# Layer norm's scale and shift on the rows instead of in the weights, in an eight-core graph network kernel

**Trace summary.** One profiled execution on the slowest core, in us unless ns is written; L12 is line 12 of the kernel. 1 busy time (PEld: TensorE's weight loads), 2 busy tenths in 40 slices (PEclk: granted clock), 3 DMA queues, 4 the chain that ended last, 5 costly groups with the idle time before them and its releaser, 6 DMA issues.

```text
span 471.1 us, 7620 instructions; the slowest of 8 cores (461.4 to 471.1 us)
## 1 busy us (share of the span) xinstructions
PE 413.0 (88%) x2822; PEld 348.6 (74%) x2822; DVE 240.4 (51%) x689; ACT 210.3 (45%) x535; POOL 165.7 (35%) x196
## 2 busy tenths in 40 slices
PE   5998779978888889799998899898999897789991
PEld 5987466957677757689776798596688766689991
DVE  3642244235424364555776646633633465877464
ACT  2334544824554454304663136584574664231221
POOL 5299823210517076323426325221112010213632
PEclk8756965999779978789998999799699899999996
DMA  7600310001301020000000000000000000000000
GB/s 213 213 1 2 90 45 24 0 24 46 112 1 46 24 59 10 0 24 1 23 24 10 14 1 1 24 2 1 1 1 0 1 1 2 1 0 1 2 22 22
DMA packets 7620, 12.82 MB, mean 27 GB/s; under 512 B 800, under 2 KB 3872, under 8 KB 7456
## 3 DMA queue, kind: packets, MB, share of 16 engines
q1 hardware_dynamic: 7584, 12.34, 8.8%
HBM read 11.29 MB, written 1.05 MB: 26 GB/s over the span
## 4 chain that ended last, share of the span: by engine, by line
PE 51%; DVE 9%; ACT 8%; issue 4%; POOL 3%; POOLq 0%; DVEq 0%
PE bank L1265 9%; PE bank L1272 8%; PE bank L1267 8%; PE bank L1459 5%; PE bank L1440 5%; PE bank L1258 3%; ACT S L810 3%; PE bank L1606 3%; ACT PT L780 2%; PE bank L1259 2%; PE bank L1260 2%; PE bank L1394 2%; DVE S L1081 2%; PE bank L1578 1%; PE bank L1551 1%
## 5 line engine op out<-in xcount | busy, mean ns | idle before, releaser
L810 ACT ACTIVATE S<-S,nmax 128x256 f32<-128x256 f32 x128 | 63.8, 499 | 53.9 <-DVE nmax L1081 53.8
L1081 DVE CUSTOM_DVE_ANT_0 S<-bank,nb 128x256 f32<-128x256 f32 x128 | 48.3, 420 | 40.3 <-PE bank L1260 40.1
L611 POOL TENSOR_TENSOR rstd<-rstd,power 128x2 f32<-128x2 f32 x20 | 15.1, 753 | 144.3 <-DVE rstd L1026 144.3
L780 ACT ACTIVATE PT<-bank 128x512 f32<-128x512 f32 x66 | 38.9, 590 | 45.4 <-PE bank L1440 37.7
L1440 PE MATMUL bank<-ident,S 128*128 128x128 f32 x256 | 50.2, 327 | 10.1 <-ACT PT L780 7.7
L1440 PEld LDWEIGHTS bank<-ident,S 128*128 128x128 f32 x256 | 33.6, 164 | 27.1 <-issue 12.0
L670 POOL TENSOR_SCALAR hh<-hf 128x512 fp32r<-128x512 f32 x31 | 20.9, 676 | 91.2 <-ACT hf L830 56.4
L1459 PE MATMUL bank<-PT,V 128*32 128x256 f32 x256 | 40.7, 447 | 10.3 <-ACT PT L780 9.6
L1265 PE MATMUL bank<-tTh,WH 128*128 128x256 f32 x176 | 49.7, 311 | 0.1
L1123 DVE TENSOR_TENSOR hl<-hf,hh 128x512 fp32r<-128x512 f32 x31 | 26.3, 850 | 45.0 <-POOL hh L670 45.0
L1267 PE MATMUL bank<-tTh,WL 128*128 128x256 f32 x176 | 47.3, 298 | 0.0
(11 more groups left out here) (256 smaller groups left out, 983.5 us busy)
## 6 DMA issues: line engine op xcount, KB each, us to landing
rc<-weights SPq DMA_DIRECT2D x22, 256.0 KB, 2.7
rowv<-rows SPq DMA_DIRECT2D x1, 1280.0 KB, 10.9
xin<-x SPq DMA_DIRECT2D x4, 256.0 KB, 2.9
adjb<-adj SPq DMA_DIRECT2D x4, 256.0 KB, 3.9
out<-res_y SPq DMA_DIRECT2D x4, 256.0 KB, 2.1
S<-weights SPq DMA_DIRECT2D x3, 256.0 KB, 5.5
hf<-weights SPq DMA_DIRECT2D x1, 512.0 KB, 11.5
res_y<-weights SPq DMA_DIRECT2D x1, 512.0 KB, 12.9
```

What stands on the lines that cost most here:

```text
L780: e.activation(dst, src, ACT.Copy).then_inc(done, 1)
L810: e.activation(S[:, h % SLOTS, r, :], S[:, h % SLOTS, r, :], ACT.Exp, bias=nmax[:, h % SLOTS, r:r + 1], scale=-1.0, accum_out=rsum[:, r, h ...
L1081: e.tensor_tensor_reduce(S[:, h % SLOTS, r, :], halved(h % 2)[:, r, :], nbias[s][a][:, r, :], 1.0, 3.3e38, ALU.add, ALU.min, nmax[:, h % S ...
```

**Old kernel.**

| | before |
|---|---|
| time, median of 3 runs | 474.15 us (472.69 to 477.92) |
| profiled execution, span of the slowest core | 471.1 us |
| spans of the 8 cores | 461.4 to 471.1 us |
| PE (TensorE) busy | 413.0 us (88%) |
| DVE (VectorE) busy | 240.4 us (51%) |
| ACT (ScalarE) busy | 210.3 us (45%) |
| POOL (GpSimd) busy | 165.7 us (35%) |
| chain that ended last | PE 51%, DVE 9%, ACT 8%, POOL 3% |
| granted TensorE clock, 10 to 20 us / 20 to 30 us | 0.57 / 0.77 |

**Reference program.**

```python
def _ln(x, g, b):
    mu = jnp.mean(x, axis=-1, keepdims=True)
    var = jnp.mean((x - mu) ** 2, axis=-1, keepdims=True)
    return (x - mu) * jax.lax.rsqrt(var + EPS) * g + b
nx = _ln(x, ln1_g, ln1_b)
q = (nx @ wq + bq)        # k and v likewise, 8 heads of 32 features
scores = q @ k.T / np.sqrt(HD) + bias      # bias: 0.1 * adj * adj, or -inf where adj == 0
out = softmax(scores) @ v
x1 = x + (out @ wo + bo)
n2 = _ln(x1, ln2_g, ln2_b)
x = x1 + gelu(n2 @ w1 + b1) @ w2 + b2
# then: masked attention of 8 heads with a layer norm, masked attention of one head with a
# layer norm, and a gated unit over neighbour sums of 4 labels with a layer norm
```

**Patch.** The norm of the first layer takes the form that the later norms have: `centre` subtracts the mean and multiplies by the scale's row, `norm` multiplies by the inverse deviation and adds the shift's row. The scales and shifts move from the columns (`cols`) to the rows (`rows`), and the two of the first norm are loaded by themselves, ahead of the first weights. `fold_first` and `fold_w1` go, and so does the multiplication of w1 by the scale on POOL. Wq, wk and wv have a semaphore each instead of one together, and each is split in one instruction of 512 columns instead of two of 256. The list of steps begins in another order: x, the norm's rows, the first weights, the columns, then the first adjacency; VectorE does its small constants after the first norm. The allocation of the program also gets `dynamic_dma_scratch_size=8192`.

```diff
 STEPS = [
-    ("gains",), ("warm", 22), ("load_x", 0, 0), ("first", "q0"), ("load_cols",), ("stats", 0, "in"), ("load_adj", 0, 0),
-    ("load_first",), ("load_x", 1, 0), ("load_second",), ("load_adj", 1, 0), ("load_ring",), ("norm", 0, "in"),
-    ("turn", 0, "in"), ("first_low", "q0"), ("first", "k0"), ("first", "v0"), ("turn_low", 0, "in"), ("first_low", "k0"),
-    ("prep_copy", 0), ("prep_bias", 0), ("prep_mask", 0), ("fold_first",), ("qk", 0, 0), ("first_low", "v0"),
+    ("warm", 22), ("load_x", 0, 0), ("load_ln",), ("load_first",), ("load_cols",), ("first", "q0"), ("stats", 0, "in"),
+    ("centre", 0, "in"), ("load_adj", 0, 0), ("load_x", 1, 0), ("load_second",), ("load_adj", 1, 0), ("load_ring",),
+    ("norm", 0, "in"), ("gains",), ("turn", 0, "in"), ("first_low", "q0"), ("first", "k0"), ("first", "v0"),
+    ("turn_low", 0, "in"), ("first_low", "k0"), ("prep_copy", 0), ("prep_bias", 0), ("prep_mask", 0), ("qk", 0, 0),
...
             def load_first():
-                for name in FIRST:
-                    load(raw(name, 0), name, DC, first_in)
+                for n, name in enumerate(FIRST):
+                    load(raw(name, 0), name, DC, first_in[n])
...
             def first(name):
-                e.wait_ge(gain_ok, 1)
-                e.wait_ge(first_in, 16 * len(FIRST))
-                for c in range(DC):
-                    g = qgain[:, c:c + 1] if name == "q0" else col("ln1_g", c)
-                    e.activation(WH[:, WAT[name] + c, :], raw(name, 0)[:, c * D:c * D + D], ACT.Copy, scale=g).then_inc(first_hi, 1)
+                e.wait_ge(first_in[FIRST.index(name)], 16)
+                e.activation(chunk(WH, name, 0), raw(name, 0), ACT.Copy, scale=-QSCALE if name == "q0" else 1.0).then_inc(first_hi, 1)
...
             def norm(s, which):
                 wait(rstd_ok, "stats")
                 for r in range(RT):
-                    if which in ("in", "mid"):
-                        tsc(nx[:, s, r, :], source(s, which)[:, r, :], mv[:, s, r, 0:1], rstd[:, s, r:r + 1],
-                            ALU.subtract, ALU.mult).then_inc(norm_ok, 1)
-                    else:
-                        dst = (y if which == "fin" else nx)[:, s, r, :]
-                        wait(cent_ok, "centre", 2, 1 - r)
-                        stt(dst, dst, rstd[:, s, r:r + 1], gains(which)[1], ALU.mult, ALU.add).then_inc(norm_ok, 1)
+                    dst = (y if which == "fin" else nx)[:, s, r, :]
+                    wait(cent_ok, "centre", 2, 1 - r)
+                    stt(dst, dst, rstd[:, s, r:r + 1], gains(which)[1], ALU.mult, ALU.add).then_inc(norm_ok, 1)
...
-            def fold_first():
-                e.wait_ge(first_in, 16 * len(FIRST))
-                e.wait_ge(cols_in, 16)
-                for n, name in enumerate(FIRST):
-                    for m in range(DC):
-                        for c in range(DC):
-                            ins = e.matmul(bank[:, 3, DC * n + m:DC * n + m + 1], raw(name, 0)[:, c * D + m * P:c * D + m * P + P],
-                                           col("ln1_b", c), start=c == 0, stop=c == DC - 1)
-                ins.then_inc(fold_mm, 1)
...
-            def fold_w1():
-                e.wait_ge(fold_ok, 4)
-                e.wait_ge(w1_in, 16 * DC)
-                for f in range(FF // P):
-                    for c in range(DC):
-                        ins = e.matmul(bank[:, 3, f:f + 1], w1_raw[c][:, f * P:f * P + P], col("ln2_b", c),
-                                       start=c == 0, stop=c == DC - 1)
-                ins.then_inc(fold_mm, 1)
```

More of the change, by code:

```diff
@@ L64 @@
 NCOL = DC * (len(COLS) - 1) + FF // P
-ROWV = ["bo0", "b2", "bo1", "bo2", "g1", "be1", "g2", "be2", "g3", "be3"]
+ROWV = ["ln1_g", "ln1_b", "ln2_g", "ln2_b", "bo0", "b2", "bo1", "bo2", "g1", "be1", "g2", "be2", "g3", "be3"]
 RAT = {n: j for j, n in enumerate(ROWV)}
-BAT = {"q0": 0, "k0": 2, "v0": 4, "q1": 6, "r": 8, "z": 10, "nh": 12, "b1": 14}
+BAT = {"q0": 0, "q1": 2, "r": 4, "z": 6, "nh": 8}
 STEPS = [
-    ("gains",), ("warm", 22), ("load_x", 0, 0), ("first", "q0"), ("load_cols",), ("stats", 0, "in"), ("load_adj", 0, 0),
-    ("load_first",), ("load_x", 1, 0), ("load_second",), ("load_adj", 1, 0), ("load_ring",), ("norm", 0, "in"),
-    ("turn", 0, "in"), ("first_low", "q0"), ("first", "k0"), ("first", "v0"), ("turn_low", 0, "in"), ("first_low", "k0"),
-    ("prep_copy", 0), ("prep_bias", 0), ("prep_mask", 0), ("fold_first",), ("qk", 0, 0), ("first_low", "v0"),
[L83 to L102, removed]
@@ new lines @@
+    ("norm", 1, "in"), ("residual", 0, "in"), ("score", 0, 0, 0), ("residual", 1, "in"), ("turn_p", 0, 0, 0),
+    ("prep_copy", 1), ("split", "w1", 0), ("score", 0, 0, 1), ("split", "w1", 1), ("score", 0, 0, 2),
+    ("turn_p", 0, 0, 1), ("prep_bias", 1), ("score", 0, 0, 3), ("turn", 1, "in"), ("score", 0, 0, 4),
+    ("split", "w1", 2), ("turn_low", 1, "in"), ("qk", 1, 0), ("v", 1, 0), ("prep_mask", 1), ("pv", 0, 0, 0),
+    ("split", "w1", 3), ("pv", 0, 0, 1), ("qk_low", 1, 0), ("pv", 0, 0, 2), ("turn_p", 0, 0, 2), ("split", "w2", 0),
@@ new lines @@
+    ("split", "w2", 1), ("turn_p", 0, 0, 3), ("score", 0, 0, 5), ("score", 0, 0, 6), ("turn_p", 0, 0, 4),
+    ("pv", 0, 0, 3), ("score", 0, 0, 7), ("turn_p", 0, 0, 5), ("split", "w2", 2), ("pv", 0, 0, 4), ("pv", 0, 0, 5),
+    ("pv", 0, 0, 6), ("turn_p", 0, 0, 6), ("turn_p", 0, 0, 7), ("recip", 0, 0), ("pv", 0, 0, 7), ("split", "w2", 3),
+    ("recip_turn", 0, 0), ("heads", 0, 0), ("heads_low", 0, 0), ("score", 1, 0, 0), ("score", 1, 0, 1),
+    ("score", 1, 0, 2), ("proj", 0, "o0"), ("turn_p", 1, 0, 0), ("split", "q1", 0), ("split", "k1", 0),
@@ new lines @@
+    ("turn_p", 1, 0, 1), ("stats", 0, "mid"), ("centre", 0, "mid"), ("pv", 1, 0, 0), ("score", 1, 0, 3),
+    ("pv", 1, 0, 1), ("turn_p", 1, 0, 2), ("norm", 0, "mid"), ("score", 1, 0, 4), ("turn", 0, "norm"),
+    ("residual", 0, "mid"), ("turn_low", 0, "norm"), ("split", "v1", 0), ("keeps", 0), ("split", "o1", 0),
+    ("turn_p", 1, 0, 3), ("score", 1, 0, 5), ("pv", 1, 0, 2), ("pv", 1, 0, 3), ("turn_p", 1, 0, 4), ("up", 0, 0),
+    ("up_low", 0, 0), ("turn_p", 1, 0, 5), ("up", 0, 1), ("up_low", 0, 1), ("score", 1, 0, 6), ("up", 0, 2),
@@ L103 @@
+    ("centre", 1, "mid"), ("fold2", 1), ("score", 0, 1, 1), ("turn_p", 0, 1, 0), ("split", "wd", 0), ("score", 0, 1, 2),
     ("turn_p", 0, 1, 1), ("pv", 0, 1, 0), ("score", 0, 1, 3), ("norm", 1, "mid"), ("score", 0, 1, 4), ("pv", 0, 1, 1),
@@ L116 @@
[L116 to L140, removed]
@@ L156 @@
-    ("up", 1, 3), ("up_low", 1, 2), ("up_low", 1, 3), ("score", 0, 1, 7), ("down", 1, 2), ("down", 1, 3), ("pv", 0, 1, 5),
+    ("score", 1, 1, 0), ("score", 1, 1, 1), ("proj", 0, "o1"), ("stats", 0, "l1"), ("split", "zh", 0),
+    ("centre", 0, "l1"), ("turn_p", 1, 1, 0), ("turn_p", 1, 1, 1), ("norm", 0, "l1"), ("score", 1, 1, 2),
+    ("score", 1, 1, 3), ("turn", 0, "l1"), ("score", 1, 1, 4), ("pv", 1, 1, 0), ("residual", 0, "l1"), ("pv", 1, 1, 1),
+    ("split", "nh", 0), ("turn_p", 1, 1, 2), ("turn_low", 0, "l1"), ("a2", 0), ("pv", 1, 1, 2), ("turn_p", 1, 1, 3),
@@ new lines @@
+    ("score2", 0), ("score", 1, 1, 5), ("load_adj", 0, 1), ("masks", 0), ("split", "zi", 0), ("split", "ni", 0),
+    ("pv", 1, 1, 3), ("turn_p", 1, 1, 4), ("score", 1, 1, 6), ("turn_p2", 0), ("count", 0), ("z2", 0), ("count_low", 0),
+    ("prep_copy", 0), ("spread", 0, 0), ("turn_p", 1, 1, 5), ("turn", 0, "z2"), ("prep_bias", 0), ("prep_mask", 0),
+    ("turn_low", 0, "z2"), ("score", 1, 1, 7), ("proj", 0, "vo2"), ("pv", 1, 1, 4), ("turn_p", 1, 1, 6),
+    ("pv", 1, 1, 5), ("stats", 0, "l2"), ("spread", 0, 1), ("centre", 0, "l2"), ("norm", 0, "l2"), ("hidden", 0),
@@ new lines @@
+    ("cand", 0), ("qk", 0, 0), ("residual", 0, "in"), ("qk_low", 0, 0), ("v", 0, 0), ("recip_turn", 1, 1),
+    ("heads", 1, 1), ("turn_adj", 1), ("heads_low", 1, 1), ("score", 0, 0, 0), ("score", 0, 0, 1), ("proj", 1, "o1"),
+    ("turn_p", 0, 0, 0), ("stats", 1, "l1"), ("score", 0, 0, 2), ("centre", 1, "l1"), ("turn_p", 0, 0, 1),
+    ("norm", 1, "l1"), ("turn_back", 0), ("score", 0, 0, 3), ("pv", 0, 0, 0), ("turn", 1, "l1"), ("turn_low", 1, "l1"),
+    ("pv", 0, 0, 1), ("turn_p", 0, 0, 2), ("stats", 0, "fin"), ("score", 0, 0, 4), ("centre", 0, "fin"),
@@ new lines @@
+    ("residual", 1, "l1"), ("norm", 0, "fin"), ("a2", 1), ("pv", 0, 0, 2), ("turn_p", 0, 0, 3), ("score", 0, 0, 5),
+    ("score2", 1), ("pv", 0, 0, 3), ("load_adj", 1, 1), ("turn_p", 0, 0, 4), ("masks", 1), ("score", 0, 0, 6),
+    ("turn_p2", 1), ("turn_p", 0, 0, 5), ("prep_copy", 1), ("count", 1), ("count_low", 1), ("z2", 1), ("prep_bias", 1),
+    ("spread", 1, 0), ("store", 0), ("turn", 1, "z2"), ("turn_low", 1, "z2"), ("prep_mask", 1), ("score", 0, 0, 7),
+    ("pv", 0, 0, 4), ("proj", 1, "vo2"), ("stats", 1, "l2"), ("turn_p", 0, 0, 6), ("centre", 1, "l2"), ("spread", 1, 1),
@@ new lines @@
+    ("gates_out", 1), ("gates", 1), ("cand", 1), ("qk", 1, 0), ("qk_low", 1, 0), ("recip_turn", 0, 0), ("v", 1, 0),
```

(46 more changed lines are left out.)

133 lines of the change are left out of this document (48 added, 85 removed).

**Outcome.** The kernel now needs 2.6% more time.

| | before | after |
|---|---|---|
| median | 476.03 us (472.69 to 480.75, 4 runs) | 486.75 us (480.46 to 488.07, 4 runs) |
| ratio after / before | | 1.0265 [1.0198, 1.0332] |
| profiled execution's own time | 474.15 us | 480.46 us |
| spans of the 8 cores in it | 461.4 to 471.1 us | 473.2 to 478.7 us |

The kernel became slower by 2.65%, where 472.5 us was predicted.

What follows compares the result with a forecast made beforehand. TensorE was taken to bound the span, and a chain of engines ending in TensorE's instruction order the first 28 us. Sum: 474.15 - 2.1 + 0.9 + 0.5 = 472.5 us, range 467.5 to 477.

Steps and rivals of the forecast that it cites:

- The start's gain of 2.1 us: At the kernel's start: the q product would start near 13.3 us instead of 15.41, and the 2.1 us carry through.
- taking out the second fold gains nothing: The second fold's 32 products from 22.99 us fill time in which TensorE waits anyway, so no second gain was counted.
- Two passes for each norm, counted as 0.9 us of 2.6: Eight first-layer norms on VectorE: 2.6 us if all lay on the path; a third, 0.9 us, counted as VectorE is half idle.
- the clock's term: At the start: less TensorE work before 13 us may leave the clock low through the k products, adding 0.5 us.
- the strongest way to the other side: All norm passes bind and the clock stays low through the k and v products, some 3 us: 478 us in all.

**Why the prediction was wrong.**

**The main cause.** The kernel took 486.75 instead of 476.03 us because TensorE's granted clock is at its low level for longer, above all once, near the end: in the last 8-head attention of the program (of the second layer, behind every instruction that was changed) it stays at 1.2 GHz for 17.1 us on seven cores of the new kernel and for 23.9 on one, where it was low for 3.4 us on every core of the old. That costs 5.6 us, between 368 and 390 us of the new kernel. It is followed by one more low stretch of 6.8 us near 415 us, which costs another 3.3 us; seven of the 8 new cores have that one, and two of the old. In the two traces the new kernel's mean core ends 10.6 us later than the old one's; 7.8 of them come behind 368 us, with these two stretches, and 2.9 ahead of it. The instructions around the long stretch are the same in both kernels.

Three runs show that the stretch costs this much and that a small edit nearby decides it. Four matmuls less in front of it in the new kernel brought the low time back to 3.4 us, took the stretch near 415 us away too, and brought the median core from 477.2 to 468.5 us. Three transposes more in the old kernel, 0.36 us of work, brought the 17.1 us onto three of its cores, the later stretch with it, and took the whole to 481.2 us, 1.7% more than the old. And 12 matmuls more within the stretch cut it to 6.8 us, and the kernel with more work was 6 us shorter at its median core (471.2 against 477.2 us), at 1.015 of the old kernel's time instead of 1.027. The first two change TensorE's work ahead of the fall as well as its timing; a pure delay was not tried.

The smaller loss between 285 and 340 us, where two of the changed norms also lie, is about 3 us at the mean core. A clock of 0.89 was granted in 280 to 310 us on all 8 new cores, on 3 of the 8 old ones, and on 7 of 8 of the old kernel with two-pass norms alone. So the passes alone seem to bring it (one trace of that kernel), and that kernel still ended at 1.003 of the old; the new kernel without the passes has it on five cores.

**The start's gain of 2.1 us** was right: the q product began at 13.18 us instead of 15.41, and 1.2 us of it were left at the first head. The step that taking out the second fold gains nothing held too: with that part alone out of the old kernel the first score maximum came no earlier (26.5 against 26.4 us at the median core).

**Two passes for each norm, counted as 0.9 us of 2.6.** The forecast took a third of the 2.6 us that they would cost if all lay on the path. With seven of the eight put alone into the old kernel the time was 1.003 of it (0.997 to 1.0085) and the median core 1.9 us longer, of which about 1 us goes with its clock: within the bound of 2.6 us and above the third that was counted. With all taken out of the new kernel it still took 485.45 us, and five of its cores had the 17.1 us. The forecast's term was of the right order, and it isn't the cause.

**The step that failed is the clock's term**, "less work on TensorE before 13 us may also leave the clock low through the k products; I count 0.5 us". It was mis-sized twentyfold, and at the wrong place. The clock was asked about for the first 25 us, where the edit is; the loss came behind 285 us, most of it behind 368. At the start the clock went the other way: its first low stretch lasted 10.2 us on seven cores and 13.7 on one before, and 6.8 us on five and 10.2 on three after. By the line through the old kernel's cores (span against clock) the clock is worth about 10 of the 12.3 us at the median core. The same step bent the strongest way to the other side, which put the low clock at the k and v products of the start and came to 478 us: the mechanism was named, and its place and its size were not. That case also lay above the range's own end, 477 us.

A warning stood in the rows of the old kernel: its 8 cores did the same work in 461.4 to 471.1 us, at clocks of 0.917 to 0.882, so cores with equal work lay 2% apart with their clock. That called for more than 0.07 on slower by over 1%. It was no bound, though: the fastest new core (473.2 us) is slower than the slowest old one (471.1 us), since no old core had the long stretch at this place.

**What stays open.** Where the few tenths of a us of shift come from. Neither the passes alone nor the w1 part alone put into the old kernel bring the long stretch, and the new kernel without the passes has it on five cores. So it is the rest (the other order at the start, the splits as the weights land, the first fold gone, the scratch size of the allocation) or several parts together; that is by elimination and was not tried part by part. Between about 305 us and the place in question the new kernel falls back by 0.3 us against the old one with two-pass norms, in steps of some hundredths of a us, the largest of 0.13 us between two maxima. I can name no single instruction that does it. And the one traced execution of the new kernel is its shortest: in the other two undisturbed ones the slowest core took 484.8 and 485.2 us at a clock of 0.847 and 0.848, and where they lost that was not seen.

The Trainium skill, on the page "TensorE: Matmul & The Clock Gate", in "What's actually happening", says that "the default state is throttled, and activity releases the throttle". The run with 12 more matmuls agrees with it (6.8 us low in place of 17.1). The long stretch itself shows that being busy did not release it here: the clock stayed low for 17.1 us while TensorE was busy for 16.26 of 17.00 us.
